# One-hot rows for chunks of six node blocks, cut to the blocks a tile meets, and another split of the table clearing

## The diff under test

A chunk has 6 node blocks instead of 4, and the `hot` of a unit is computed only for the blocks that its tile meets, no longer for the whole chunk. The ring of `hot` has 11 buffers instead of 16, with 768 columns instead of 512. A pair may be taken later than the first use of its bank's next pair in VectorE's program, up to 6 units behind it in the same position. In the preparation, each of its 14 steps clears 2 pieces of the tables instead of 1; 3 of the 45 pieces instead of 9 are left to GpSimd at the start of the edge phase.

```diff
-LATE = 9
+LATE = 3
+PER_STEP = 2
-CHUNK = 4
+CHUNK = 6
-BEHIND = 10
+BEHIND = 6
-HOT = 16
+HOT = 11
...
-                    mine.append({"chunk": chunk, "tile": b, "lot": FIRST_LOT[batch] + b // LOT, "width": (h1 - h0) * P,
+                    mine.append({"chunk": chunk, "tile": b, "lot": FIRST_LOT[batch] + b // LOT,
+                                 "from": blocks[0] - h0, "to": blocks[-1] + 1 - h0,
...
-                after = min(after, self.pairs[q + 3]["first"] - 1)
+                first = self.pairs[q + 3]["first"]
+                after = min(after, first + HOT - 5, self.at_position[self.units[first]["position"]][-1])
...
-                clear_tables(sp, keep["zeros"], pieces, tables_zeroed, EARLY + s, EARLY + s + 1)
+                clear_tables(sp, keep["zeros"], pieces, tables_zeroed, min(EARLY + PER_STEP * s, len(pieces)),
+                             min(EARLY + PER_STEP * (s + 1), len(pieces)))
...
-                nc.vector.tensor_scalar(hot[:, u % HOT, 0:unit["width"]], keep["count"][:, 0:unit["width"]],
+                needed = slice(unit["from"] * P, unit["to"] * P)
+                nc.vector.tensor_scalar(hot[:, u % HOT, needed], keep["count"][:, needed],
                                         offset[:, c % 2, at:at + 1], None, ALU.is_equal).then_inc(hot_made, 1)
```

More of the change, by code:

```diff
@@ L282, in gnn_kernel @@
             keep["cols"] = edges.enter_context(nc.sbuf_tensor("cols", [P, sh.groups, FIELDS], I16))
-            keep["count"] = edges.enter_context(nc.sbuf_tensor("count", [P, GROUP], U16))
+            keep["count"] = edges.enter_context(nc.sbuf_tensor("count", [P, CHUNK * P], U16))
             keep["rank_row"] = edges.enter_context(nc.sbuf_tensor("rank_row", [P, GROUP], I16))
@@ L516, in _ @@
                                  rows_u.rearrange("q b k e -> q b (k e)")).then_inc(rows_stored, 16)
-            clear_tables(sp, keep["zeros"], pieces, tables_zeroed, EARLY + steps, len(pieces))
+            clear_tables(sp, keep["zeros"], pieces, tables_zeroed, EARLY + PER_STEP * steps, len(pieces))
             sp.wait_ge(key_copied, NB)
@@ L535, in _ @@
                       allow_small_or_imprecise_dtypes=True).then_inc(const_made, 1)
-            pool.iota(count[:], pattern=[[1, GROUP]], base=0, channel_multiplier=0,
+            pool.iota(count[:], pattern=[[1, CHUNK * P]], base=0, channel_multiplier=0,
                       allow_small_or_imprecise_dtypes=True).then_inc(const_made, 1)
@@ L760, in _ @@
                                                src_r[:, b, :].rearrange("q (p t) -> q p t", t=TILES), float(GROUP),
-                                               count[:].rearrange("q (t p) -> q p t", t=TILES),
+                                               count[:, 0:GROUP].rearrange("q (t p) -> q p t", t=TILES),
                                                ALU.mult, ALU.add).then_inc(order_made, 1)
```

## The computation

```python
h = relu(layernorm(x))
edge_in = concat([h[dst], edge_attr], axis=1)                        # 400000 x 128
flow_out = segment_sum(mlp2(edge_in, Wo1, bo1, Wo2, bo2) * (src < dst), src)
flow_in  = segment_sum(mlp2(edge_in, Wi1, bi1, Wi2, bi2) * (src > dst), src)
out = x + mlp2(concat([flow_in, flow_out], axis=1), Wn1, bn1, Wn2, bn2)
# mlp2(h, W1, b1, W2, b2) = relu(relu(h @ W1 + b1) @ W2 + b2); segment_sum adds the rows of equal src
```

## Where the time went without the edit

| what | value |
|---|---|
| time, median of 3 | 4802.49 us (4794.92 to 4816.24) |
| profiled execution: its time, its span | 4802.31 us, 4800.5 us |
| busy PE, DVE, ACT, POOL | 4240.8, 4050.8, 3008.6, 3799.6 us |
| `hot` on VectorE (L1088) | 4479 instructions, 1419.3 us busy |
| matmuls of `hot` (L1206) | 14988, 1528.1 us busy |
| scatters on GpSimd (L1387) | 2296, 3707.5 us busy, 1615 ns each, 808.7 us idle ahead of them |

### Profiler output for the unedited kernel

The page is one execution under the profiler, slowest core; times in us unless marked ns, Lnnn a source line. Parts: engine busy times, 40 slices in busy tenths (PEclk is TensorE's granted clock), DMA queues, the critical chain, the costliest instruction groups (busy, mean ns, idle before and its releaser), DMA issues. The chain is left out here.

```text
span 4800.5 us, 121104 instructions
## 1 busy us (share of the span) xinstructions
PE 4240.8 (88%) x35383; PEld 3560.2 (74%) x35383; DVE 4050.8 (84%) x16118; ACT 3008.6 (63%) x6309; POOL 3799.6 (79%) x2349
## 2 busy tenths in 40 slices
PE   5688789999999999999999999999999999999865
PEld 4466567787777777777777778887778778888753
DVE  7666578888888888988888988899888899999964
ACT  4588766666666666666666666666666665554222
POOL 5588888888888888888888888888888888888751
PEclk9899999999999999999999999999999999999987
DMA  7877676666766666766667666667666666666456
GB/s 271 224 139 135 119 134 122 116 122 113 131 115 120 118 119 115 131 121 120 116 115 129 120 117 122 114 119 131 118 120 119 116 125 110 107 111 105 63 121 199
DMA packets 951619, 609.82 MB, mean 127 GB/s; under 512 B 706960, under 2 KB 834197, under 8 KB 948636
## 3 DMA queue, kind: packets, MB, share of 16 engines
q1 hardware_dynamic: 492312, 475.77, 34.8%
q0 software_dynamic: 331296, 79.09, 28.0%
q10 hardware_dynamic: 127370, 47.16, 4.0%
HBM read 435.57 MB, written 166.11 MB: 125 GB/s over the span
## 5 line engine op out<-in xcount | busy, mean ns | idle before, releaser
L1387 POOL DMA_INDIRECT flow<-flow_sb,slot_u x2296 | 3707.5, 1615 | 808.7 <-issue 629.9
L1206 PE MATMUL ps_s<-tile_sb,hot 128*128 128x193 bf16 x14988 | 1528.1, 249 | 273.4 <-DVE hot L1088 250.6
L1206 PEld LDWEIGHTS ps_s<-tile_sb,hot 128*128 128x128 bf16 x14988 | 1276.7, 99 | 463.9 <-DVE hot L1088 419.9
L1088 DVE TENSOR_SCALAR hot<-count,offset 128x512 bf16<-128x512 uint16 (+2 forms) x4479 | 1419.3, 377 | 6.8 <-DVE offset L1082 0.2
L1253 PE MATMUL ps_z<-w_second,hidden 128*128 128x128 f32 x6256 | 854.9, 281 | 57.3 <-ACT hidden L1328 56.8
L1253 PEld LDWEIGHTS ps_z<-w_second,hidden 128*128 128x128 f32 x6256 | 779.3, 196 | 78.4 <-ACT hidden L1328 77.9
L1263 PE MATMUL ps_h<-maskedT,w_edge 128*128 128x512 f32 x1564 | 826.2, 610 | 0.0
L1298 ACT ACTIVATE maskedT<-ps_t 128x512 f32<-128x512 f32 x782 | 460.6, 589 | 537.3 <-PE ps_t L1239 527.8
L1275 PEld LDWEIGHTS ps_f<-both,same 128*128 128x128 f32 x4592 | 605.7, 192 | 209.3 <-issue 189.3
L1328 ACT ACTIVATE hidden<-ps_h 128x512 f32<-128x512 f32 x782 | 461.4, 590 | 380.1 <-PE ps_h L1266 376.8
L1134 DVE SCALAR_TENSOR_TENSOR same<-keys_sb,col,tri 128x128 f32<-128x128 uint16 x2296 | 669.2, 343 | 0.0
(11 more groups left out here) (133 smaller groups left out, 3679.9 us busy)
## 6 DMA issues: line engine op xcount, KB each, us to landing
keys_sb<-row_keys SPq DMA_DIRECT2D x574, 256.0 KB
edges_sb<-in_edge_attr SPq DMA_DIRECT2D x782, 128.0 KB
order_sb<-order_keys SPq DMA_DIRECT2D x208, 256.0 KB
stash<-in_order ACTq DMA_DIRECT2D x208, 196.0 KB
tile_sb<-stash SPq DMA_DIRECT2D x104, 392.0 KB
flow<-flow_sb,slot_u POOLq DMA_INDIRECT x2296
keys_sb<-row_keys SPq DMA_DIRECT2D x208, 128.0 KB
window<-proj SPq DMA_DIRECT2D x782, 31.5 KB
```

The lines of the kernel that those rows point to most:

```text
L1088: nc.vector.tensor_scalar(hot[:, u % HOT, 0:unit["width"]], keep["count"][:, 0:unit["width"]], offset[:, c % 2, at:at + 1], None, ALU.is_e ...
L1206: last = nc.tensor.matmul(ps_s[:, q % 3, side * SPAN:(side + 1) * SPAN], hot[:, u % HOT, b * P:(b + 1) * P], tile_sb[:, unit["lot"] % FIN, ...
L1387: pool.indirect_dma_start(out=tables[c], out_offset=bass.IndirectOffsetOnAxis(ap=slot_u[:, k % FLOWS, t:t + 1], axis=0), in_=flow_sb[:, k ...
```

## A guess before measuring

GpSimd's scatters were taken to bound most of the edge phase, VectorE the tail from 4400 us. Tail, body and clearing terms summed to 27 us off, giving 4775 us, range 4742 to 4808.

## Timing with the edit

The edit hardly moved the run time (+0.31%).

The kernel after takes 4811.78 us (median of 20 runs, 4800.3 to 4824.96), the kernel before 4796.99 us (20 runs, 4784.25 to 4816.24). The ratio is 1.0031, with a 95% interval of 1.0022 to 1.0039: slower by 0.3%, where 4775 us was forecast, counted off from the 4802.49 us of before's first three runs. The profiled execution of after took 4809.36 us, with a span of 4807.3 us.

The account below looks back on a forecast made before the run.

Parts of the forecast that it names:

- GpSimd's scatters set the pace over most of the edge phase: Edge phase, 2400 to 3600 us: GpSimd's scatters with issue gaps fill 1188 of 1200 us; VectorE only fills buffers ahead.
- Its own pace of 1.93 us: Tail from 4400 us: GpSimd's time per scatter, at which its 118 scatters would take 228 of 280 us.
- 20 to 28 us off the tail, at most 5 in the body: Savings from 270 us less VectorE one-hot work: 20 to 28 us from 4400 us on, at most 5 where GpSimd binds.
- A fifth of 110 to 140 us: Tail: the share of VectorE's `hot` work there expected to go, put at 20 to 28 us.
- The clearing: Start of edge phase: clearing 6 pieces earlier moves bytes into the preparation, between 5 us gained and 5 lost.
- 65 ns a block and 50 to 60 ns fixed: VectorE's one-hot rows: estimated cost of a row, from 320 ns at full width and 284 at 384 columns.
- The sum of 1150 us: VectorE's one-hot work after the change: some 3300 rows of 4.5 blocks at about 350 ns, instead of 1419 us.
- The rival that was named: Tail and body: TensorE's 19.9 us wait for pairs doubles or more, giving 4830 us; slower overall had chance 0.09.

## Review

### Why the prediction was wrong

The forecast was 4775 us, faster; measured were 4811.78 us, slower by 0.31%: just outside the range (4742 to 4808), and within 0.5%, to which it had given a chance of 0.34. The main cause: GpSimd's scatters, which set the pace, take longer beside VectorE's wider one-hot rows, 1641 ns instead of 1615, and 2296 of them make 60.0 us, more than all that the change saved. That wider rows by themselves lengthen scatters is shown by one pair of runs: a kernel with chunks of 4, before's rings and clearing and rows of at most 512 columns took 4781.28 us with scatters of 1613 ns; with most of its rows (3044 of 4479) computed over 768 columns of which the last 256 are unused, and a shorter ring of them, for which VectorE waited 1.4 us in all, it took 4878.22 us with scatters of 1658 ns, and GpSimd's idle time did not rise (790.6 and 783.5 us). The size fits the change too. Against the first kernel of that pair (3703.8 us of scatters), 3044 rows of 768 columns go with 103.1 us more, the 3082 of the kernel with chunks of 6 and uncut rows with 101.3, and the 1739 of after with 63.7: 33 to 37 ns a row in all three.

Step by step:

- "GpSimd's scatters set the pace over most of the edge phase": right. In every kernel here the end of the last scatter, plus 97 to 99 us, is the span. VectorE lost 322 us of work, 106 of them in the middle stretch from 2400 to 3600 us, and the kernel gained nothing by it there.
- "Its own pace of 1.93 us" for a scatter with its gap: this is the step that failed. It was taken as a constant of GpSimd, so the sum had no term for it. It depends on what VectorE does meanwhile: 1611 ns and 0.3 us of gap in the middle stretch before, 1648 ns after, and 611 scatters in 1200 us instead of 620.
- 20 to 28 us off the tail, at most 5 in the body: right in kind, and too small for the tail. GpSimd's wait for messages there fell from 50.4 to 11.7 us. (A fifth of 110 to 140 us, as it was worked out, is 22 to 28.) Its idle time between scatters fell by 45.2 us in all, 25.4 of them waits for a table's last add, which also shrink when scatters get longer. Take the 60.0 us off the measured time and put these 25.4 back, and it is some 4777 us, by estimate: the rest of the sum was near.
- The clearing, "between 5 us gained and 5 lost": the first scatter starts 7.2 us earlier. With the old clearing put back the kernel took 4808.43 us, which can't be told from 4811.78.
- The price of a one-hot row, "65 ns a block and 50 to 60 ns fixed": wrong in its parts. Within a run of rows the median time from the start of one to the start of the next is 163, 196, 229, 263, 296 and 329 ns for 1 to 6 blocks, that is 33 ns a block and 130 ns fixed. The sum of 1150 us was near the 1095.2 us measured, as fewer rows mattered more than fewer columns. The Trainium skill, page "VectorE: DVE Perf Modes", section "Mode 4×_2P — both tricks at once", gives four elements a cycle for such an operation, and its section "Specifications" a clock of 0.96 GHz; the trace agrees, as 128 columns in 33 ns are 3.9 a nanosecond, four to a cycle of that clock.
- The rival that was named, TensorE waiting for PSUM pairs to be taken: it came (19.9 us in 9 waits became 63.6 us in 69), and it wasn't the cause. GpSimd's waits fell all the same, and the run with wide rows and chunks of 4, where TensorE waits only 23.4 us for this, is the slowest of all.

How a row's width reaches a scatter can be seen where a scatter lies wholly inside a run of rows. The timeline of the kernel with cut rows and chunks of 4, and then of the same kernel with 768 columns (start, duration, engine, line, operation, count):

```profile
2418.60 1.94 DVE L1089 TENSOR_SCALAR hot<-count,offset 128x512 bf16<-128x512 uint16 x6
2418.87 1.55 POOL L1388 DMA_INDIRECT flow<-flow_sb,slot_u  x1 [0.30 <-issue]
```

```profile
2423.97 2.15 DVE L1091 TENSOR_SCALAR hot<-count,offset 128x768 bf16<-128x768 uint16 x6
2424.14 1.74 POOL L1390 DMA_INDIRECT flow<-flow_sb,slot_u  x1 [0.30 <-issue]
```

Beside six rows of 512 columns the scatter takes 1.55 us, which is what the shortest take (1549 ns); beside six of 768 it takes 1.74. Over whole executions, scatters beside whose first 1550 ns VectorE worked on rows of a single width and on nothing else took on average, over 1550 ns: 28 ns with 512 columns in before (97 scatters) and 30 in the kernel with cut rows (65); 176 with 768 columns in after (24) and 155 in the kernel with widened rows (93); and 85 with 384 columns (166), where each wide row was made in two halves.

The rows are not shown to be all of it. A second theory was that a VectorE with less to do waits for the scatters, falls into step with them, and meets them more often with another instruction at a bad moment. In the profiles of before and after, 694 and 514 scatters began beside a one-hot row, and their time over 1550 ns went from 19.1 to 50.4 us, 31.3 of the 60.0. But 290 began beside the masking product (512 f32 columns) instead of 212, and theirs went from 66.3 to 88.0, another 21.7. In the pair of runs that differ in width that number did not rise (248 and 237). So falling into step can hold a part of this change's loss, and no run separates it.

The likely mechanism, not shown by a run of its own, is a shared way into SBUF. The Trainium skill, page "SBUF — State Buffer", section "Who interferes with whom", says that VectorE and GpSimd share a pair of SBUF ports, that a `tensor_scalar` in a two-port mode, if it issues first, holds the pair for the whole instruction, and that GpSimd is blocked meanwhile, descriptor writing included. That wide rows lengthen scatters (1.55 to 1.74 us above) agrees with it. That a scatter passes through six back-to-back rows of 512 columns with no loss, and that rows of 384 cost more than rows of 512 (85 ns and 28 to 30), does not follow from that rule.

What stays open: why 512 columns are so cheap. Cutting each wide row into halves of 384 brought the scatter to 1629 ns only (4806.67 us), and cutting it into 512 and 256 brought it to 1647 (4833.66 us). By the width of a single row both should have been near 1613. Both kernels have chunks of 6, so these two runs leave room for something else that comes with such chunks; the pair above only shows that wide rows cost as much without them. The rhythm of a run (263 ns from row to row with 512 columns, 229 with 384, 263 and 196 by turns, 329 with 768) may decide, by how GpSimd's accesses fall into it; no run here varied the rhythm alone. It was not measured either how much of the gain of chunks of 6 could be kept with rows that leave the scatters alone.

### What to carry to other kernels

Where GpSimd issues indirect DMAs and paces a kernel, their duration isn't a constant: after any change of VectorE's instructions, compare the mean of a scatter before looking at who waits for whom, for 26 ns a scatter were 60 us here. The shape of VectorE's instructions counts, not only their sum: VectorE did 322 us less and the pace fell. The cheap test is to widen one instruction over columns that nobody reads and leave all else as it is.

### What the runs showed of the hardware that was not expected

- The 4-block row of 512 columns, 263 ns from row to row, costs a scatter 28 to 30 ns when such rows run beside it throughout; 768 columns cost 155 to 176 ns (197 in the run with chunks of 6 and uncut rows, 56 scatters, one of them over 2 us longer), and 384 columns 85 ns. The cost doesn't grow evenly with the width.
- Scatters have a sharp floor: the shortest takes 1549 ns in seven of the eight executions and 1550 in the other.
- An indirect DMA of GpSimd also meets VectorE's other instructions: in before, among the scatters from 1000 to 4400 us, those that found VectorE at the masking product of 512 f32 columns (679 ns) when they started took 322 ns over 1550 on average (163 scatters), and those that found it idle 5 ns (203).
